# Residual of images 0 and 1 added by VectorE to the attention projection, instead of by an identity product on TensorE

## The chip, the core and the metric

One core of a Trainium2 chip runs the whole kernel as one launch. The metric is the device time of that launch in microseconds. All engine names are those of the profile: PE is TensorE (PEld its weight load), DVE VectorE, ACT ScalarE, POOL GpSimd, SP SyncE.

## The reference

A small vision tower on 4 images. Each image gives 256 tokens of 192 numbers and one class token, so 257 rows per image.

```python
h = tok(x, ...)                                   # 3 levels of patches, interpolated, fused
h = concatenate([cls_tok, h], axis=1)
h = h + attn(layernorm(h), w_qkv, w_proj, b_proj) # 8 heads of 24; softmax over 257 keys
h = h + ffn(layernorm(h), router_w, router_b, w1, w2, w3)
```

`ffn` sends each row to the one of 8 experts with the highest router score (192 to 512 to 192, silu gate), and multiplies the result by that score's softmax value. All is float32. The change is in the first `h +`.

## The kernel before, in words

The rows of `h` are kept in tiles of 128 rows on the 128 partitions: tiles 0 and 1 are image 0, 2 and 3 image 1, and so on to 7; tile 8 holds the four class tokens. `h1` (192 columns) is the row before attention and `h1_x` (8 columns) its product with the router weights, so that after attention only the projection's share has to be added to both. They lie side by side in `hx`, 200 columns (`CE`) to a tile, and `wproj_sb` holds the projection's weights and their product with the router's in the same 200 columns.

**The attention loop** (lines 945 to 973 for TensorE, 1205 to 1220 for ScalarE, 600 to 613 for GpSimd, 1549 to 1581 for VectorE) has 16 steps, one for each pair of heads in score order. Each engine walks the same hand-written list, `PLAN` (lines 339 to 361). In each step TensorE computes score products (`scores`, `turned_scores`), VectorE takes row maxima of the first kind from PSUM (`maxes`, L1414), ScalarE takes exponentials of the second kind (`exps`, L1151). `attention(step)` waits for all maxima and exponentials of the steps before (lines 857, 858), and for the queries less their maxima (`qa_ready`, made by `queries_over`, L1434). Between two steps' products TensorE does the tasks of the list: `q`, `k`, `v` (projections to queries, keys, values), `cs` and `ct` (the class token's scores), `nt` (transposing the negated maxima, L820), `pv` (probabilities by values), `pj` (the attention projection with the residual), `rk` (the rank of each row within its expert). `("pj", 0)` is the last task of step 9 and `("pj", 1)` the only one of step 13; images 2 and 3 and the class tokens (b = 4) come after the loop, by hand. Step 10 holds `("lg", 0)`, the choice of experts of image 0, and step 11 `("rk", 0)`.

**PSUM banks.** The list's tasks take banks 5, 6 and 7 in turn (`spare`, line 932). Before a task, TensorE waits until the task three places before it has been read; for `pj` the signal is `rows_ready`.

**The projection of image b** in the kernel before:

- TensorE, `first_residual` (line 883): an identity product that puts `hx` of two tiles, 128x400, into the bank; then `project` (line 889), four products of 128x200 on top of it, in float32, which the profile shows as two passes each.
- VectorE, `second_residual` (line 1446): `bn_stats` of the two tiles from PSUM (L1451), a copy of the 2x8 router columns to `h2_x` (L1454, signals `rows_read`), `bn_aggr` (L1457) and eps (L1459, signals `var2_ready`).
- ScalarE, `keep_rows` (line 1178): after `rows_read`, copies the two tiles' 192 columns, 128x384, from PSUM to `rows` and signals `rows_ready`.
- GpSimd, `row_deviations` (line 568): power -0.5 of the variances (L515). In `send_rows` (line 573) it scatters finished rows to the expert regions in HBM.

**What stands in the queues around image 1's projection.** In step 13 VectorE finishes attention group 4 (L1440 to L1443), takes the maxima, then `class_key_max(7)` (L1428), `class_normed(3)` (L1398, L1401) and `second_residual(1)`. GpSimd computes `over` (L592) from L1428. ScalarE does the step's exponentials, the list's tasks, which are `keep_rows(1)`, and only then `class_key_exps(7)` (L1157) on `over`. TensorE's `attention(14)` follows `project(1)`, and behind it comes `nt` of group 7, which transposes what L1157 wrote. VectorE's `queries_over(7)` (L1434) and `choose(1)` (L1469 on) come after `second_residual(1)`.

**After the loop** come the last projections, ranks and scatters, five keep-warm products on TensorE, and the expert slots: 128 routed rows at a time are read back, normalised, multiplied by the weights of one expert and written out. The weights of the 8 regular slots are loaded during the attention loop.

Of the kernel before, what the change touches and what calls it, by code (L numbers as in the profile page):

```python
# [24 lines left out]
ALU = mybir.AluOpType  # L25
# [13 lines left out]
C = 192  # L39
# [5 lines left out]
G = H // HG  # L45
# [12 lines left out]
ROW = C + 4  # L58
CE = C + E
CX = C + E + H  # L60
REG = (B * S + P - 1) // P * P
MORE = (B * S - 1) // P
SLOTS = E + MORE
# [50 lines left out]
def build(nc, pix0, runs0, pix1, pix2, idx, idx_row, lwt, wft, bf, cls_tok, wqk, wv, wqt, wproj, wpt, rw, rb, wup, w3,  # L114
          consts, grids, interp2, out):
    with ExitStack() as ctx:
# [17 lines left out]
        def sem(name):  # L134
# [8 lines left out]
        k = sb("k", [P, K_END])  # L143
# [8 lines left out]
        wqk_sb = sb("wqk_sb", [KH, 2, 2, G, P])  # L152
        wvx_sb = sb("wvx_sb", [KH, 2, CX])
        wqt_sb = sb("wqt_sb", [P, G, C])
        wproj_sb = sb("wproj_sb", [P, G, CE])
# [9 lines left out]
        run_hot, _ = carve(0, P, 2, SELECTED, P, of=wup_sb)  # L165
# [21 lines left out]
        xn1, _ = carve(0, P, CLS, C, of=xn1_rows)  # L187
        px0b, _ = carve(0, P, HALVES, B, GP, V0, of=xn1_rows)
# [32 lines left out]
        h2_x = sb("h2_x", [P, TILES, E])  # L221
# [14 lines left out]
        rows = sb("rows", [P, TILES, ROW])  # L236
        hx = sb("hx", [P, TILES, CE])
        h1, h1_x = hx[:, :, 0:C], hx[:, :, C:CE]
        rows_i = rows[:, :, :].bitcast(I32)
        stat2 = sb("stat2", [P, LATE, 6])  # L240
# [59 lines left out]
        q_mm, q_ev, k_mm, k_ev, wvx_mm, wvx_ev, cm_ready, h1x_ready, pool_done, xcp_ready, vcls_set = (  # L300
            sem(n) for n in ("q_mm", "q_ev", "k_mm", "k_ev", "wvx_mm", "wvx_ev", "cm_ready", "h1x_ready", "pool_done", "xcp_ready",
                             "vcls_set"))
# [3 lines left out]
        csc_mm, cmax_ready, cexp_ready, cnorm_ready, cp_t, cp_ev, rows_read, rows_ready, top_ready = (  # L306
            sem(n) for n in ("csc_mm", "cmax_ready", "cexp_ready", "cnorm_ready", "cp_t", "cp_ev", "rows_read",
                             "rows_ready", "top_ready"))
# [12 lines left out]
        grids_in, dve_done, h1_ready = (sem(n) for n in ("grids_in", "dve_done", "h1_ready"))  # L321
# [311 lines left out]
        def _(pe):  # L633
            def mm(dst, lhs, rhs, first, last):
                return pe.matmul(dst, lhs, rhs, start=first, stop=last)  # L635
# [47 lines left out]
            for t in range(2):  # L683
                last = pe.transpose(bank[5][0:KH, t * B:(t + 1) * B], xn1c[:, t:C:2], ident[0:B, 0:B])
# [18 lines left out]
            for t in range(2):  # L703
                last = mm(bank[6][0:KH, 300:300 + E], k[0:KH, K_ONE:K_ONE + KH], rw_sb[:, t, :], t == 0, t == 1)
# [5 lines left out]
            for g in range(G2):  # L710
                last = mm(bank[5][0:EMB, 0:B * N2], lwt_sb[:, G1 + g, :], px2t[:, :, g, :], g == 0, g == G2 - 1)
# [20 lines left out]
            for t in range(2):  # L732
                for g in range(G):
                    last = mm(small[0:KH, t * H + g * HG:t * H + (g + 1) * HG], wqt_sb[:, g, t:C:2], k_cls[:, g, :],
                              True, True)
# [8 lines left out]
            for g in range(G1):  # L744
                last = mm(bank[4][0:EMB, 0:B * N1], lwt_sb[:, g, :], px1t[:, :, g, :], g == 0, g == G1 - 1)
# [3 lines left out]
            for pair in range(2):  # L749
                last = mm(bank[3][:, pair * C:(pair + 1) * C], e1[:, pair * P:(pair + 1) * P], wft_sb[:, 1, :], True, True)  # L750
# [15 lines left out]
            for b in range(B):  # L766
# [4 lines left out]
                for half in range(HALVES):  # L771
                    dst = bank[b][:, half * C:(half + 1) * C]
                    mm(dst, tok_l[:, b, half, :], tok_r[:, :], True, False)
                    at = K_I1 + ((b % 2) * HALVES + half) * P
                    last = mm(dst, k[:, at:at + P], f1[:, b // 2, :], False, True)
# [113 lines left out]
            def project(b, dst):  # L889
                if b < B:  # L890
                    pe.wait_ge(ot_ready, G * (b + 1))
                n = HALVES if b < B else 1
                for i in range(n):
                    for g in range(G):
                        lhs, m = (ot[:, b, g, i * P:(i + 1) * P], P) if b < B else (ot[:, :, g, N], B)
                        last = mm(dst[0:m, i * CE:(i + 1) * CE], lhs, wproj_sb[:, g, :], False, (i, g) == (n - 1, G - 1))
                last.then_inc(proj_mm, 1)

            def rank(b, dst):
# [14 lines left out]
            def count(_, dst):  # L914
# [7 lines left out]
            work = {  # L922
                "xt": (turn_tokens, xt1_ev), "v": (values_of, v_ev),
                "q": (lambda n, dst: queries_or_keys("q", n, dst), q_ev),
                "k": (lambda n, dst: queries_or_keys("k", n, dst), k_ev),
                "nt": (turn_maxes, qa_ready),
                "cs": (class_scores, cexp_ready), "ct": (class_turn, cp_ev),
                "pj": (project, rows_ready), "rk": (rank, place_ready),
            }
            last_turns = []  # L930

            def spare(kind, n):

                if len(last_turns) >= len(RING):
                    before, m = last_turns[-len(RING)]
                    pe.wait_ge(work[before][1], m + 1)
                last_turns.append((kind, n))
                if kind == "pj":
                    first_residual(n, SPARE[kind, n])
                work[kind][0](n, SPARE[kind, n])  # L940

# [119 lines left out]
        def _(act):  # L1061
# [21 lines left out]
            for g in range(G):  # L1083
                last = copy(vcls[:, g, :], k[:, K_VD:K_VD + P])
# [93 lines left out]
            def keep_rows(b):  # L1178
                t, n, m = tiles(b)
                act.wait_ge(rows_read, b + 1)  # L1180
                copy(rows[0:m, t:t + n, 0:C],
                     SPARE["pj", b][0:m, 0:n * CE].rearrange("p (i c) -> p i c", i=n)[:, :, 0:C]).then_inc(rows_ready, 1)

            work = {"xt": rows_turned, "v": values_made, "q": queries, "k": keys, "cs": class_exps, "rk": route_exps,
                    "pj": lambda b, _: keep_rows(b)}

            def tasks(plan):
                for kind, n in plan:
# [68 lines left out]
        def _(dve):  # L1257
            done = [0]

            def then(ins):  # L1260

                done[0] += 1
                ins.then_inc(dve_done, 1)
                dve.wait_ge(dve_done, done[0])
# [86 lines left out]
            for t in range(2):  # L1351
                last = dve.scalar_tensor_tensor(out=rwc_sb[:, t, :], in0=bank[6][0:KH, 300:300 + E], scalar=-1.0 / C,
                                                in1=rw_sb[:, t, :], op0=ALU.mult, op1=ALU.add)
# [92 lines left out]
            def second_residual(b, src):  # L1446
                t, n, m = tiles(b)
                dve.wait_ge(proj_mm, b + 1)
                out = src[0:m, 0:n * CE].rearrange("p (i c) -> p i c", i=n)
                for i in range(n):  # L1450
                    last = dve.bn_stats(stat2[0:m, i, :], out[:, i, 0:C])  # L1451
                done[0] += 1
                last.then_inc(dve_done, 1)
                dve.tensor_copy(h2_x[0:m, t:t + n, :], out[:, :, C:CE]).then_inc(rows_read, 1)  # L1454
                dve.wait_ge(dve_done, done[0])
                for i in range(n):
                    last = dve.bn_aggr(rows[0:m, t + i, C:C + 2], stat2[0:m, i, :])  # L1457
                then(last)
                dve.tensor_scalar(vare[0:m, t:t + n], rows[0:m, t:t + n, C + 1], EPS, None, ALU.add)\  # L1459
                   .then_inc(var2_ready, 1)  # L1460
# [79 lines left out]
            def place_with_probs(b, src):  # L1540
# [3 lines left out]
            work = {"nt": queries_over, "cs": class_max, "ct": class_turned,  # L1544
                    "pj": second_residual, "lg": choose, "rk": place_with_probs}
# [184 lines left out]
```

## Time and profile before

| | us |
|---|---|
| median of 3 runs | 195.96 |
| lowest and highest run | 194.4, 196.88 |
| the profiled execution, its own time | 195.34 |
| its span, first to last instruction | 193.4 |
| TensorE busy | 172.1 |
| VectorE busy | 101.5 |
| ScalarE busy | 68.7 |
| GpSimd busy | 52.9 |

Times in the profile are counted from the first instruction. The profiled execution's own time is 1.94 us longer than its span. Names of tiles come without trailing digits (`h_x` is `h2_x`, `stat` is `stat2`), and large buffers that are shared have the name of the whole: `heads` is queries, keys and values, `area` probabilities. Line 635 is the helper through which all products but the transposes go, so a product is known by its operands; L1068 is ScalarE's copy helper.

### The profile page before, as it was taken

The numbers are of one execution on the slowest core, as the hardware profiler recorded it, in microseconds if no ns is written. First come the engines' busy times: TensorE is split into PE (matmuls) and PEld (weight loads), VectorE is DVE, ScalarE is ACT, GpSimd is POOL, SyncE is SP. The second block draws the span as 40 slices with busy tenths as digits, with TensorE's granted clock in tenths as the row PEclk, the third lists the DMA queues.
The fourth block names the chain that finished last, engine by engine and source line by source line (L and its number), as shares of the span: only waits on it lengthen the run. The fifth ranks groups of instructions, "written<-read, shape, count | busy, mean of one in ns | idle before, by whom it ended". The sixth has DMA issues, their size and how long they took to land. (4 is left out here: it accounts for less than half of the span.)

```text
span 193.4 us, 3469 instructions
## 1 busy us (share of the span) xinstructions
PE 172.1 (89%) x1196; PEld 115.5 (60%) x1196; DVE 101.5 (52%) x337; ACT 68.7 (36%) x189; POOL 52.9 (27%) x80
## 2 busy tenths in 40 slices
PE   7999999989979999999998994768899999999830
PEld 3989896777748666667656562413366666655420
DVE  6889345493764666567777477711233333332300
ACT  2130123136456364344555513501233333333300
POOL 6877774141100110011041043620011111111240
PEclk9999999999999999999999998597999999999997
DMA  5971100499999999994010000112214995000000
GB/s 188 279 180 16 6 5 4 134 272 272 256 269 211 244 415 404 412 409 186 3 43 0 3 21 21 64 42 57 51 42 124 371 382 234 14 20 20 20 21 15
DMA packets 18095, 27.71 MB, mean 143 GB/s; under 512 B 2251, under 2 KB 14141, under 8 KB 18074
## 3 DMA queue, kind: packets, MB, share of 16 engines
q1 hardware_dynamic: 16258, 24.68, 42.2%
q0 software_dynamic: 1632, 2.07, 4.0%
q10 hardware_dynamic: 184, 0.69, 1.0%
q8 instruction: 12, 0.20, 0.5%
q14 instruction: 9, 0.07, 0.1%
HBM read 18.51 MB, written 9.11 MB: 143 GB/s over the span
## 5 line engine op out<-in xcount | busy, mean ns | idle before, releaser
L635 PE MATMUL psum<-wup_sb,area 64*128 64x512 f32 (+1 forms) x64 | 26.0, 657 | 0.6 <-ACT area L1068 0.6
L1414 DVE TENSOR_REDUCE nmax<-psum 128x2 f32<-128x512 f32 x32 | 20.4, 685 | 9.3 <-PE psum L635 9.3
L618 POOL DMA_INDIRECT out<-area,y_row x10 | 9.9, 992 | 51.1 <-DVE area L1608 51.1
L509 POOL DMA_INDIRECT area<-pix,idx_sb x22 | 21.4, 971 | 7.2 <-issue 6.0
L1151 ACT ACTIVATE area<-psum 128x512 f32<-128x512 f32 x32 | 17.1, 598 | 15.6 <-PE psum L635 15.6
L1068 ACT ACTIVATE area<-psum 128x256 f32<-128x256 f32 (+5 forms) x26 | 12.8, 494 | 20.4 <-PE psum L980 13.1
L635 PE MATMUL psum<-heads,wqk_sb 96*128 96x257 f32 (+1 forms) x80 | 19.5, 371 | 0.7 <-ACT heads L1068 0.5
L635 PE MATMUL psum<-heads 32*128 32x256 f32 x256 | 18.5, 399 | 0.9 <-DVE nmax L1414 0.7
L1599 DVE TENSOR_TENSOR area<-area,psum 128x512 f32<-128x512 f32 x10 | 6.9, 687 | 23.3 <-ACT area L1229 16.1
L635 PE MATMUL psum<-w_sb,wup_sb 128*128 128x192 f32 x80 | 17.2, 366 | 0.0
L635 PEld LDWEIGHTS psum<-heads,wqk_sb 96*128 96x128 f32 x80 | 12.9, 189 | 6.1 <-issue 4.0
L635 PEld LDWEIGHTS psum<-wup_sb,area 64*128 64x128 f32 (+1 forms) x64 | 8.3, 195 | 12.1 <-issue 11.2
L635 PEld LDWEIGHTS psum<-heads 32*128 32x128 f32 x256 | 11.9, 183 | 5.7 <-issue 5.3
L635 PEld LDWEIGHTS psum<-w_sb,wup_sb 128*128 128x128 f32 x80 | 14.8, 214 | 0.9 <-issue 0.9
L592 POOL TENSOR_TENSOR over<-nm_pad,tok_x 128x8 f32<-128x8 f32 x8 | 1.6, 205 | 40.8 <-DVE nm_pad L1428 40.8
L564 POOL DMA_INDIRECT routed_rows<-rows,pos_i x9 | 8.9, 991 | 12.7 <-DVE rows L1499 8.6
L1229 ACT ACTIVATE area<-psum 128x512 f32<-128x512 f32 x10 | 6.0, 597 | 16.8 <-PE psum L635 16.8
L635 PE MATMUL psum<-w_sb,area 128*128 128x192 f32 x64 | 11.7, 326 | 0.0
L635 PEld LDWEIGHTS psum<-w_sb,area 128*128 128x128 f32 x64 | 10.2, 190 | 0.0
L1293 DVE TENSOR_TENSOR w_sb<-psum,w_sb 128x384 f32<-128x384 f32 x10 | 5.5, 554 | 8.6 <-PE psum L635 8.6
L635 PE MATMUL psum<-heads,area 128*64 128x192 f32 (+2 forms) x64 | 9.0, 471 | 0.7 <-ACT area L1068 0.7
L635 PE MATMUL psum<-area,heads 128*32 128x257 f32 x128 | 9.0, 386 | 0.0
(182 smaller groups left out, 270.6 us busy)
## 6 DMA issues: line engine op xcount, KB each, us to landing
routed_rows<-empty SPq DMA_DIRECT2D x8, 882.0 KB, 13.2
wup_sb<-wup SPq DMA_DIRECT2D x8, 768.0 KB, 14.1
w_sb<-w SPq DMA_DIRECT2D x8, 384.0 KB, 16.0
heads<-wup SPq DMA_DIRECT2D x4, 768.0 KB, 5.1
heads<-w SPq DMA_DIRECT2D x4, 384.0 KB, 5.9
area<-routed_rows SPq DMA_DIRECT2D x8, 98.0 KB, 1.9
k<-consts ACTq DMA_DIRECT2D x1, 660.5 KB
wqk_sb<-wqk SPq DMA_DIRECT2D x1, 384.0 KB, 5.5
```

What stands on the lines that cost most here:

```text
L509: pool.indirect_dma_start(out=dst, out_offset=None, in_=src, in_offset=bass.IndirectOffsetOnAxis(ap=idx_sb[:, col:col + 1].bitcast(U32), a ...
L564: pool.indirect_dma_start(out=scratch, out_offset=bass.IndirectOffsetOnAxis(ap=pos_i[0:n, t:t + 1].bitcast(U32), axis=0), in_=rows[0:n, t, ...
L592: pool.tensor_tensor(over[:, r, :, :], nm_pad[:, r, :, DEN:P:HP], less, ALU.subtract).then_inc(over_ready, 1)
L618: pool.indirect_dma_start(out=out, out_offset=bass.IndirectOffsetOnAxis(ap=y_row[:, i:i + 1], axis=0), in_=y[:, i, :], in_offset=None, bou ...
L635: return pe.matmul(dst, lhs, rhs, start=first, stop=last)
L1068: return act.activation(dst, src, ACT.Copy)
L1151: act.activation(pt[:, h, :, 0:N], T_BANK[head][:, :].rearrange("p (j n) -> p j n", j=HALVES), ACT.Exp).then_inc(pt_ready, 1)
L1229: act.activation(gate[:, :], bank[0][:, :], ACT.Silu).then_inc(gate_ready, 1)
L1293: dve.tensor_tensor(picked, bank[PICK_BANK[j % len(PICK_BANK)]][:, 0:2 * RUN * B * V0] .rearrange("p (i c t) -> p i c t", i=2, t=RUN), pla ...
L1414: dve.tensor_reduce(nmax[:, head // HG % 2, :, head % HG], S_BANK[head][:, :].rearrange("p (i n) -> p i n", i=HALVES), AX_X, ALU.max, nega ...
L1599: dve.tensor_tensor(hid[:, :], gate[:, :], bank[1][:, :], ALU.mult).then_inc(hid_ready, 1)
```

## The change

For images 0 and 1 (`ADDED = 2`) TensorE doesn't issue the identity product, and the projection's first product of each tile starts the accumulation. VectorE adds `h1` to the projection from PSUM into `rows` (128x384) and `h1_x` to the router columns into `h2_x` (128x16), the first signalling `rows_read` and the second `rows_ready`; it waits for the first add and takes the statistics from `rows` in SBUF. ScalarE's `keep_rows` leaves the list, so it stays for images 2 and 3 and the class tokens only.

```diff
--- before.py
+++ after.py
@@ -58,6 +58,7 @@
 ROW = C + 4
 CE = C + E
 CX = C + E + H
+ADDED = 2
 REG = (B * S + P - 1) // P * P
 MORE = (B * S - 1) // P
 SLOTS = E + MORE
@@ -893,7 +894,8 @@
                 for i in range(n):
                     for g in range(G):
                         lhs, m = (ot[:, b, g, i * P:(i + 1) * P], P) if b < B else (ot[:, :, g, N], B)
-                        last = mm(dst[0:m, i * CE:(i + 1) * CE], lhs, wproj_sb[:, g, :], False, (i, g) == (n - 1, G - 1))
+                        last = mm(dst[0:m, i * CE:(i + 1) * CE], lhs, wproj_sb[:, g, :], b < ADDED and g == 0,
+                                  g == G - 1 and (b < ADDED or i == n - 1))
                 last.then_inc(proj_mm, 1)
 
             def rank(b, dst):
@@ -935,7 +937,7 @@
                     before, m = last_turns[-len(RING)]
                     pe.wait_ge(work[before][1], m + 1)
                 last_turns.append((kind, n))
-                if kind == "pj":
+                if kind == "pj" and n >= ADDED:
                     first_residual(n, SPARE[kind, n])
                 work[kind][0](n, SPARE[kind, n])
 
@@ -1181,8 +1183,7 @@
                 copy(rows[0:m, t:t + n, 0:C],
                      SPARE["pj", b][0:m, 0:n * CE].rearrange("p (i c) -> p i c", i=n)[:, :, 0:C]).then_inc(rows_ready, 1)
 
-            work = {"xt": rows_turned, "v": values_made, "q": queries, "k": keys, "cs": class_exps, "rk": route_exps,
-                    "pj": lambda b, _: keep_rows(b)}
+            work = {"xt": rows_turned, "v": values_made, "q": queries, "k": keys, "cs": class_exps, "rk": route_exps}
 
             def tasks(plan):
                 for kind, n in plan:
@@ -1447,12 +1448,23 @@
                 t, n, m = tiles(b)
                 dve.wait_ge(proj_mm, b + 1)
                 out = src[0:m, 0:n * CE].rearrange("p (i c) -> p i c", i=n)
-                for i in range(n):
-                    last = dve.bn_stats(stat2[0:m, i, :], out[:, i, 0:C])
-                done[0] += 1
-                last.then_inc(dve_done, 1)
-                dve.tensor_copy(h2_x[0:m, t:t + n, :], out[:, :, C:CE]).then_inc(rows_read, 1)
-                dve.wait_ge(dve_done, done[0])
+                if b < ADDED:
+                    dve.wait_ge(h1x_ready, 1 + t + n)
+                    dve.tensor_tensor(rows[:, t:t + n, 0:C], out[:, :, 0:C], h1[:, t:t + n, :], ALU.add)\
+                       .then_inc(rows_read, 1)
+                    dve.tensor_tensor(h2_x[:, t:t + n, :], out[:, :, C:CE], h1_x[:, t:t + n, :], ALU.add)\
+                       .then_inc(rows_ready, 1)
+                    dve.wait_ge(rows_read, b + 1)
+                    for i in range(n):
+                        last = dve.bn_stats(stat2[0:m, i, :], rows[:, t + i, 0:C])
+                    then(last)
+                else:
+                    for i in range(n):
+                        last = dve.bn_stats(stat2[0:m, i, :], out[:, i, 0:C])
+                    done[0] += 1
+                    last.then_inc(dve_done, 1)
+                    dve.tensor_copy(h2_x[0:m, t:t + n, :], out[:, :, C:CE]).then_inc(rows_read, 1)
+                    dve.wait_ge(dve_done, done[0])
                 for i in range(n):
                     last = dve.bn_aggr(rows[0:m, t + i, C:C + 2], stat2[0:m, i, :])
                 then(last)
```

## Rows read from the trace of the kernel before

**Rows 1.** Page, part 1: busy us, share of the span and instructions of each engine.

```profile
PE 172.1 (89%) x1196; PEld 115.5 (60%) x1196; DVE 101.5 (52%) x337; ACT 68.7 (36%) x189; POOL 52.9 (27%) x80
```

**Rows 2.** Timeline of step 9; start us, us, engine, line, operation, out<-in, [idle before].

```profile
85.85 0.84 PE L635 MATMUL psum<-hx,k 128*128 128x400 f32 x2
...
86.52 1.51 PE L635 MATMUL psum<-wproj_sb,ot 128*128 128x200 f32 x8
...
88.07 0.63 DVE L1451 BATCH_NORM_STATS2 stat<-psum 128x6 f32<-128x192 f32 x2 [2.52 <-PE psum L635]
...
89.13 1.29 DVE L1414 TENSOR_REDUCE nmax<-psum 128x2 f32<-128x512 f32 x2
```

**Rows 3.** Timeline of steps 11 and 12 and the start of 13.

```profile
92.61 0.45 DVE L1440 STREAM_TRANSPOSE turn<-psum 128x256 f32<-128x256 f32 x1 [0.27 <-PE psum L635]
...
94.15 1.28 DVE L1414 TENSOR_REDUCE nmax<-psum 128x2 f32<-128x512 f32 x2
...
95.69 1.15 PE L635 MATMUL psum<-heads 32*128 32x256 f32 x16 [0.15 <-issue]
...
99.56 0.45 DVE L1440 STREAM_TRANSPOSE turn<-psum 128x256 f32<-128x256 f32 x1 [0.80 <-PE psum L635]
```

**Rows 4.** Timeline of step 13 and what follows it.

```profile
100.48 0.94 PE L635 MATMUL psum<-hx,k 128*128 128x400 f32 x2
...
101.10 1.28 DVE L1414 TENSOR_REDUCE nmax<-psum 128x2 f32<-128x512 f32 x2
...
101.25 1.52 PE L635 MATMUL psum<-wproj_sb,ot 128*128 128x200 f32 x8
...
102.47 0.17 DVE L1428 TENSOR_TENSOR nm_pad<-nmax,tok_x 128x8 f32<-128x8 f32 x1
...
102.70 1.15 PE L635 MATMUL psum<-heads 32*128 32x256 f32 x16
...
102.73 0.20 POOL L592 TENSOR_TENSOR over<-nm_pad,tok_x 128x8 f32<-128x8 f32 x1 [2.89 <-DVE nm_pad L1428]
...
103.00 0.61 DVE L1451 BATCH_NORM_STATS2 stat<-psum 128x6 f32<-128x192 f32 x2
...
103.72 0.49 ACT L1068 ACTIVATE rows<-psum 128x384 f32<-128x384 f32 x1 [1.99 <-DVE h_x L1454]
...
104.11 0.21 ACT L1157 ACTIVATE nm_pad<-over 128x8 f32<-128x8 f32 x1
...
104.21 2.05 ACT L1151 ACTIVATE area<-psum 128x512 f32<-128x512 f32 x4
...
104.46 0.41 PE L820 MATMUL psum<-k,nm_pad 128*128 128x128 f32 x2 [0.62 <-ACT nm_pad L1157]
...
104.91 0.42 DVE L1434 TENSOR_TENSOR heads<-psum,heads 128x256 f32<-128x256 f32 x1 [0.80 <-PE psum L820]
...
106.90 1.15 PE L635 MATMUL psum<-heads 32*128 32x256 f32 x16
```

**Rows 5.** Groups by line and form, VectorE; busy us, mean ns | idle before.

```profile
L1293 DVE TENSOR_TENSOR w_sb<-psum,w_sb 128x384 f32<-128x384 f32 x10 | 5.5, 554 | 8.6 <-PE psum L635 8.6
...
L1379 DVE TENSOR_SCALAR xn_rows<-psum,mv,rstd 128x192 f32<-128x192 f32 x8 | 3.4, 472 | 0.0
...
L1451 DVE BATCH_NORM_STATS2 stat<-psum 4x6 f32<-4x192 f32 x1 | 0.3, 346 | 0.0
...
L1310 DVE BATCH_NORM_STATS2 stat<-cls_x 4x6 f32<-4x192 f32 x1 | 0.3, 342 | 0.0
```

**Rows 6.** Windows: us, then busy (x) of PE, PEld, DVE, ACT, POOL; PEclk, DMA, GB/s.

```profile
102.00:105.00 3.00, 2.38 (x26) 1.58 (x24) 2.04 (x11) 1.28 (x4) 0.92 (x2) 1.00 0.00 0
...
134.00:136.00 2.00, 2.00 (x4) 0.70 (x3) 0.00 (x0) 0.60 (x1) 0.00 (x0) 0.50 0.21 50
```

**Rows 7.** Chain that ended last, in expert slots 0 and 1; start us, us, what.

```profile
131.74 4.71 PE psum L635 x8
...
138.03 2.97 PE psum L635 x8
```

## The prediction

> **What bounds the kernel now.** I read first the busy shares of the page: TensorE is busy for 89% of the span, no other engine for more than 52% [rows 1]. That says whom to ask, not what an edit is worth, so I read the timeline around the two places that the change touches, the projections of images 0 and 1 in steps 9 and 13 of the attention loop, and followed each wait. In these steps the same cycle runs: TensorE computes a step's score products, VectorE takes their maxima (L1414), and the next step's score products, which stand behind a list of other tasks, wait for these maxima. Mostly the tasks last longer and TensorE never waits. Two places are different. Ahead of step 12, the maxima end at 94.15 + 1.28 = 95.43 and the products start at 95.69 after an idle 0.15: VectorE sets the pace there, with 0.26 from its end to TensorE's start [rows 3]. In step 13 the products of the class-key turn (L820) wait 0.62 for ScalarE's exponential (L1157), and ScalarE is late because its queue holds the copy of image 1's rows (103.72, 0.49 long), which in turn waits for VectorE's reads [rows 4]. This second wait is on the chain that ended last.
>
> **TensorE's part.** Each of the two identity products is two passes of 128x400. At image 0 the first starts at 85.85 and the projection behind it at 86.52: 0.67 us go [rows 2]. At image 1 it is 101.25 - 100.48 = 0.77 us [rows 4]. Together 1.44 us, the most that this part could give by itself.
>
> **VectorE's part.** Today it reads PSUM with two statistics (0.63 for both), copies the 16 router columns, aggregates and adds eps: from 88.07 to the maxima behind it at 89.13 this takes 1.06 us [rows 2]. The change puts an add of 128x384 from PSUM and SBUF ahead, and an add of 128x16 in place of the copy of 128x16. The first has an exact counterpart in another stage, 554 ns (L1293) [rows 5]; the small one is like L1428, 0.17 [rows 4], and takes the place of a copy of the same shape, so I cost the exchange at nothing. Statistics that read SBUF instead of PSUM: on 4 rows of 192, L1310 took 342 ns from SBUF and L1451 346 from PSUM, so no change either [rows 5]. The statistics now wait for the big add, which the small add covers, and nothing stands any more between the last statistic and its reader, for which I add 0.1. So VectorE spends x = 0.55 + 0.10 = 0.65 us more per image. Bounds: below, the 256-column add of L1434, 0.42 [rows 4]; above, L1379, the slowest per column from PSUM of the operations over 100 columns, 472 ns for 192 and so 0.94 for 384, plus 0.1: 1.04 [rows 5].
>
> The Trainium skill ("VectorE: DVE Perf Modes", "The TRN2 errata — SBUF-src ops pay a fixed extra latency per instruction") gives VectorE a fixed 58 cycles per instruction from SBUF and 120 from PSUM. By its figures, an estimate, the two statistics would be 0.13 us shorter from SBUF, x would be 0.52 and the time 194.9. The two rows above differ by 4 ns, so this trace doesn't show it for statistics.
>
> **ScalarE's part.** Two copies of 0.49 go. The first one's end is covered: the maxima and the exponentials behind it aren't waited for. The second stands ahead of L1157 and is the one that counts. Its bank is released, for TensorE's ring, by the second add and no longer by ScalarE, earlier than now; the tasks that take that bank are no closer to it.
>
> **Image 0, steps 9 to 12.** TensorE finishes the projection 0.67 earlier, so VectorE, which had been idle, starts at 87.40 and ends at 87.40 + 1.06 + 0.65 = 89.11, where it ended at 89.13. TensorE is 0.67 ahead, VectorE not at all. The queue behind VectorE's residual (maxima, class normalisation, query sums, the choice of experts of image 0) has no idle time until 92.61, where it waits 0.27 for TensorE's values [rows 3]. Only this idle time and the 0.02 can be won: the step's maxima, and so step 12, come 0.94 - x = 0.29 earlier. TensorE's other 0.38 turns into waiting ahead of step 12. Then TensorE leads again: at 99.56 VectorE waits 0.80 for it [rows 3], so nothing more is lost, and all of step 13 starts 0.29 earlier.
>
> **Image 1, step 13.** The maxima end at 101.10 + 1.28 = 102.38, now 102.09; with the 0.26 as above the next attention products can start at 102.35, against 102.70 [rows 4]. TensorE would be there at 102.70 - 0.29 - 0.77 = 101.64. So of the second identity product only 0.06 is won; the rest is a new wait of about 0.7 for L1414. Behind it: these products took TensorE until 104.46 - 0.62 = 103.84, which is 1.14 after their start, so it is free at 103.49. L1157 is ready by then: L1428 at 102.18, GpSimd's L592 0.26 later and 0.20 long, then the exponential of 0.21 with no copy ahead of it, and 0.14 to TensorE, about 103.05 [rows 4]. The wait of 0.62 is gone, and L820 starts at 103.49: 0.29 + 0.06 + 0.62 = 0.97 us earlier, or 1.62 - x for another x.
>
> Does the next attention step (106.90, now 105.93) keep this? It needs ScalarE's four exponentials, 2.05 us; their first input is there after twelve of the sixteen products, some 0.9 after the start, so they end at about 103.25 + 2.05 = 105.30, and with 0.26 that is 0.37 in time. It needs L1434: VectorE's residual starts at 103.00 - 0.29 = 102.71, ends at 104.42, and L1434 (0.42) at 104.84, with 0.83 to spare after the 0.26 [rows 4]. The choice of experts of image 1 stays about where it is, and its first reader is the ranking on TensorE several groups later. After that every stage (ranking, scatters, expert slots) hangs on this chain, and nothing in it is touched. The change issues and moves no DMA and passes none of SyncE's or GpSimd's queue entries, so the gain is carried to the end.
>
> **Sum.** The profiled execution took 195.34 us, 193.4 of span and 1.94 around it. 195.34 - 0.97 = 194.37. The median of the runs shown is 195.96, 0.62 above that execution, so I forecast 195.96 - 0.97 = 195.0. A measurement of this kernel can tell about 2% from no change, that is 3.9 us; 0.97 is far below.
>
> **The clock as an unknown.** TensorE's granted clock was 1.00 in the window with the 0.62 idle, in 102 to 105, and 0.50 from 134 to 136, in the first expert slot, which TensorE enters after its wait for the routing [rows 6]. That is 1.2 in place of 2.4 GHz. The eight products of this slot took 4.71 us where those of the next took 2.97 [rows 7]: 1.74 us. Nothing in the code ties the low stretch to these products, so an earlier arrival by 1 us can put it elsewhere.
>
> **Rivals.**
> (1) The low stretch misses slot 0. For: the keep-warm products end just ahead of the slot, so little decides it. Against: the idle time ahead of the slot is a chain that the change leaves as long as it is. Gain 0.97 + 1.74: 193.2 us.
> (2) ScalarE's copy wasn't what held L1157; GpSimd or a semaphore keeps it there. Then only 0.29 is won: 195.7. Against: GpSimd's L592 began at 102.73, 1.38 ahead of L1157, and only the copy stands between [rows 4].
> (3) Slower, by the clock: the change takes 1.44 us of work from TensorE and puts waits of 0.38 and 0.7 in. If the clock falls there for one stretch such as slot 0's, that costs 1.74 and gives 195.96 - 0.97 + 1.74 = 196.7. It decides as soon as one such stretch covers more than 0.97 us' worth of products. Against: 0.62 idle left 1.00 [rows 6]. The Trainium skill ("TensorE: Matmul & The Clock Gate", "What's actually happening") says that the throttled clock is the default and activity lifts it, which by itself speaks against taking identity products out; by that rule the sum would be this rival's 196.7. The trace so far shows the clock down only around the long idle stretch.
> (4) Slower, by VectorE: image 1's residual starts at 103.00 - (0.94 - x), takes 1.06 + x, then L1434 0.42 and the 0.26 to TensorE: 103.80 + 2x. That is after 106.90, and the kernel slower, from x = 1.55. At x = 2 that is 0.9 late: 196.9. Against: no row gives more than 1.04, and even there 0.58 is won.
>
> **Chances.** Forecast 0.66, (1) 0.13, (2) 0.08, (3) 0.08, (4) 0.05. The bounds of x alone give a gain of 0.58 to 1.20, 194.8 to 195.4. The range reaches to (1) and (3), 193.3 to 196.7, and leaves out (4) and half of (1). Faster by over 2% (under 192.0) needs (1) and more: 0.02. Slower by over 2% (above 199.9): 0.01. Within: 0.97.
>
> **What would show it.** In the changed profile: a DVE add of 128x384 of about 0.55, maxima of step 10 at the same time as now, a wait of about 0.5 (0.38 and the 0.15 of today) ahead of step 12 and one of about 0.7 ahead of the attention products after the second projection, both released by L1414; no wait ahead of L820; ScalarE's L1157 over 1 us earlier; L820 0.97 earlier. I am wrong if the adds take over 0.9, if L820 still waits, if the clock is under 1.00 between 80 and 115, or if slot 0's eight products don't take about 4.7.

## The result and the profile after

| us | before | after |
|---|---|---|
| median, first measurement (4 runs each) | 195.99 | 193.2 |
| ratio, 95% interval | | 0.989 (0.984 to 0.994) |
| median, second measurement (35 and 12 runs) | 195.82 | 194.84 |
| ratio, 95% interval | | 1.000 (0.995 to 1.005) |
| profiled execution, span | 195.34, 193.4 | 193.93, 192.0 |

The ratios leave disturbed runs out on both sides, the medians don't. Both measurements are within 2%. The first median is 0.1 under the forecast's range and 2.8 us below before, the second lies inside it; their intervals don't even overlap. A gain of 1.2 us would be a ratio of 0.994: the first interval ends there, the second lies above it. So whole times don't show an effect of 1 us here. The traces show it stage by stage, to 0.01 us in the attention loop, and everything below is read from them; that the launch as a whole is shorter by as much is not shown.

Lines after the edit are shifted by one (L1414 is L1415, L635 is L636) or two (ScalarE's L1151 and L1157 are L1153 and L1159), and behind 1453 by up to twelve. The timeline of the changed kernel in step 9:

```profile
85.42 1.52 PE L636 MATMUL psum<-wproj_sb,ot 128*128 128x200 f32 x8
...
86.86 1.15 PE L636 MATMUL psum<-heads 32*128 32x256 f32 x16
86.97 0.56 DVE L1453 TENSOR_TENSOR rows<-psum,hx 128x384 f32<-128x384 f32 x1 [1.84 <-PE psum L636]
87.45 0.16 DVE L1455 TENSOR_TENSOR h_x<-psum,hx 128x16 f32<-128x16 f32 x1
87.56 0.62 DVE L1459 BATCH_NORM_STATS2 stat<-rows 128x6 f32<-128x192 f32 x2
...
88.22 0.25 DVE L1469 BATCH_NORM_AGGREGATE rows<-stat 128x2 f32<-128x6 f32 x2
...
88.58 1.28 DVE L1415 TENSOR_REDUCE nmax<-psum 128x2 f32<-128x512 f32 x2
```

TensorE goes from image 0's projection to step 10 at 86.86. The score products of step 9 are the point from which I compare distances; the timelines of the kernel before and of the changed kernel have them at

```profile
81.93 1.15 PE L635 MATMUL psum<-heads 32*128 32x256 f32 x16
```

```profile
81.50 1.15 PE L636 MATMUL psum<-heads 32*128 32x256 f32 x16
```

From there to step 10 it is 5.36, where it was 6.04. The 0.68 of the identity product [rows 2] are there. VectorE's add of 128x384 took 0.56, and from the residual's start to the next maxima it took 88.58 - 86.97 = 1.61, against 1.06: x = 0.55. The maxima are 0.12 nearer to step 9 than they were, 7.08 and 7.20; nearly all of TensorE's lead has been eaten by VectorE.

In steps 11 to 13 the timeline is to be laid beside [rows 3]. In the kernel before, the operation in front of L1440 (92.61) was

```profile
92.17 0.17 DVE L1481 TENSOR_TENSOR chosen<-topi,k 128x16 bf16<-128x16 int32 x1
```

and the changed kernel has

```profile
91.61 0.17 DVE L1493 TENSOR_TENSOR chosen<-topi,k 128x16 bf16<-128x16 int32 x1
91.70 0.44 DVE L1441 STREAM_TRANSPOSE turn<-psum 128x256 f32<-128x256 f32 x1
...
93.24 1.28 DVE L1415 TENSOR_REDUCE nmax<-psum 128x2 f32<-128x512 f32 x2
...
94.78 1.15 PE L636 MATMUL psum<-heads 32*128 32x256 f32 x16 [0.34 <-DVE nmax L1415]
...
98.65 0.45 DVE L1441 STREAM_TRANSPOSE turn<-psum 128x256 f32<-128x256 f32 x1 [0.80 <-PE psum L636]
```

VectorE has no idle time left at 91.70, where it had 0.27, and TensorE waits 0.34 for L1415 ahead of step 12. At 98.65 VectorE waits 0.80 for TensorE, as before to the hundredth: behind step 12 everything is shifted as one piece. To step 12 it is 13.28 us, before 13.76.

The timeline of step 13 and behind it, against [rows 4]:

```profile
99.56 1.62 PE L636 MATMUL psum<-wproj_sb,ot 128*128 128x200 f32 x8
...
100.19 1.28 DVE L1415 TENSOR_REDUCE nmax<-psum 128x2 f32<-128x512 f32 x2
101.56 0.17 DVE L1429 TENSOR_TENSOR nm_pad<-nmax,tok_x 128x8 f32<-128x8 f32 x1
...
101.73 1.15 PE L636 MATMUL psum<-heads 32*128 32x256 f32 x16 [0.54 <-DVE nmax L1415]
101.82 0.20 POOL L593 TENSOR_TENSOR over<-nm_pad,tok_x 128x8 f32<-128x8 f32 x1 [2.89 <-DVE nm_pad L1429]
...
102.05 0.22 ACT L1159 ACTIVATE nm_pad<-over 128x8 f32<-128x8 f32 x1 [1.23 <-POOL over L593]
102.09 0.54 DVE L1453 TENSOR_TENSOR rows<-psum,hx 128x384 f32<-128x384 f32 x1
...
102.80 0.44 PE L821 MATMUL psum<-k,nm_pad 128*128 128x128 f32 x2
102.86 2.07 ACT L1153 ACTIVATE area<-psum 128x512 f32<-128x512 f32 x4 [0.59 <-PE psum L636]
...
103.68 0.42 DVE L1435 TENSOR_TENSOR heads<-psum,heads 128x256 f32<-128x256 f32 x1
...
105.27 1.15 PE L636 MATMUL psum<-heads 32*128 32x256 f32 x16
```

The attention products behind the projection wait 0.54 for L1415; most of the second identity product became this wait. ScalarE's exponential (L1159) follows GpSimd's L593 at once, and L821 has no wait. VectorE's residual runs beside TensorE's products and is over in time: L1435 ends at 104.10, step 15 starts at 105.27.

VectorE's groups by form, the operation added and the two kinds of statistics (mean ns behind the busy us), against [rows 5]:

```profile
L1463 DVE BATCH_NORM_STATS2 stat<-psum 128x6 f32<-128x192 f32 x4 | 1.2, 354 | 1.1 <-PE psum L636 1.1
L1459 DVE BATCH_NORM_STATS2 stat<-rows 128x6 f32<-128x192 f32 x4 | 1.2, 352 | 0.0
L1453 DVE TENSOR_TENSOR rows<-psum,hx 128x384 f32<-128x384 f32 x2 | 1.1, 548 | 1.8 <-PE psum L636 1.8
```

Statistics cost the same from SBUF as from PSUM, 352 and 354 ns.

The windows of the changed kernel (the last three columns are TensorE's granted clock, DMA share, GB/s), and the chain in slots 0 and 1, against [rows 6, 7]:

```profile
80.00:95.00 15.00, 14.66 (x146) 9.81 (x148) 11.48 (x41) 6.81 (x23) 1.70 (x5) 1.00 0.60 241
95.00:105.00 10.00, 9.46 (x118) 6.13 (x114) 7.75 (x26) 5.23 (x12) 3.08 (x5) 1.00 0.07 23
105.00:115.00 10.00, 10.00 (x103) 5.92 (x96) 6.90 (x31) 3.32 (x10) 2.73 (x3) 1.00 0.06 20
```

```profile
130.06 3.06 PE psum L636 x8
...
134.70 2.97 PE psum L636 x8
```

The granted clock is 1.00 in the stretches with both new waits. But slot 0's eight products took 3.06 us and not 4.71.

**Where the 1.4 us of span come from.** The span splits into pieces that can be read off the chain. The last piece is what remains from the end of the last instruction shown to the end of the span.

| us | before | after | difference |
|---|---|---|---|
| start to step 9's score products | 81.93 | 81.50 | -0.43 |
| to step 15's score products | 24.97 | 23.77 | -1.20 |
| to slot 0's first expert product | 24.84 | 24.79 | -0.05 |
| slot 0's eight products | 4.71 | 3.06 | -1.65 |
| to the end of the last instruction | 51.63 | 51.63 | 0.00 |
| to the end of the span | 5.32 | 7.25 | +1.93 |
| span | 193.40 | 192.00 | -1.40 |

Only the second row is a stretch that the change touches. The others have to be explained, and the experiments were made for this.

### The profile page after: what moved, and what is told of

Its sections match the earlier page's. It is cut to its first block and busy times, and to the rows that moved or that the text cites. A ratio compares the mean times of both kernels' runs of the same rounds, so it can differ in the third digit from the quotient of the medians.

```text
span 192.0 us, 3463 instructions
## 1 busy us (share of the span) xinstructions
PE 169.0 (88%) x1192; PEld 114.0 (59%) x1192; DVE 102.4 (53%) x339; ACT 68.2 (36%) x187; POOL 52.8 (27%) x80
## 5 line engine op out<-in xcount | busy, mean ns | idle before, releaser
L1415 DVE TENSOR_REDUCE nmax<-psum 128x2 f32<-128x512 f32 x32 | 20.4, 685 | 9.3 <-PE psum L636 9.3
L636 PE MATMUL psum<-wup_sb,area 64*128 64x512 f32 (+1 forms) x64 | 24.3, 629 | 0.6 <-ACT area L1070 0.6
L1153 ACT ACTIVATE area<-psum 128x512 f32<-128x512 f32 x32 | 17.2, 598 | 17.9 <-PE psum L636 17.9
L636 PE MATMUL psum<-heads,wqk_sb 96*128 96x257 f32 (+1 forms) x80 | 19.5, 371 | 0.6 <-ACT heads L1070 0.5
L636 PE MATMUL psum<-heads 32*128 32x256 f32 x256 | 18.5, 399 | 1.6 <-DVE nmax L1415 1.6
L636 PE MATMUL psum<-w_sb,wup_sb 128*128 128x192 f32 x80 | 16.7, 359 | 0.0
L636 PEld LDWEIGHTS psum<-heads,wqk_sb 96*128 96x128 f32 x80 | 12.9, 189 | 6.1 <-issue 4.0
L636 PEld LDWEIGHTS psum<-heads 32*128 32x128 f32 x256 | 12.0, 183 | 6.5 <-issue 6.1
L636 PEld LDWEIGHTS psum<-w_sb,wup_sb 128*128 128x128 f32 x80 | 14.3, 209 | 0.9 <-issue 0.9
L636 PEld LDWEIGHTS psum<-wup_sb,area 64*128 64x128 f32 (+1 forms) x64 | 7.9, 187 | 11.5 <-issue 10.7
L593 POOL TENSOR_TENSOR over<-nm_pad,tok_x 128x8 f32<-128x8 f32 x8 | 1.6, 203 | 41.0 <-DVE nm_pad L1429 41.0
L636 PE MATMUL psum<-w_sb,area 128*128 128x192 f32 x64 | 11.7, 326 | 0.0
L636 PEld LDWEIGHTS psum<-w_sb,area 128*128 128x128 f32 x64 | 10.2, 190 | 0.0
L636 PE MATMUL psum<-heads,area 128*64 128x192 f32 (+2 forms) x64 | 9.0, 471 | 0.7 <-ACT area L1070 0.7
L636 PE MATMUL psum<-area,heads 128*32 128x257 f32 x128 | 9.0, 386 | 0.0
```

Of the source, the lines that this page charges most:

```text
L1153: act.activation(pt[:, h, :, 0:N], T_BANK[head][:, :].rearrange("p (j n) -> p j n", j=HALVES), ACT.Exp).then_inc(pt_ready, 1)
L1415: dve.tensor_reduce(nmax[:, head // HG % 2, :, head % HG], S_BANK[head][:, :].rearrange("p (i n) -> p i n", i=HALVES), AX_X, ALU.max, nega ...
```

## The experiments

The attention loop repeats so exactly that one execution is enough for it. All distances are from the start of step 9's score products to those of steps 12, 14 and 15.

| kernel | step 12 | step 14 | step 15 | 15 to slot 0 | slot 0 | last piece |
|---|---|---|---|---|---|---|
| before | 13.76 | 20.77 | 24.97 | 24.84 | 4.71 | 5.32 |
| before_again | 13.76 | 20.77 | 24.97 | 24.87 | 3.06 | 5.27 |
| after | 13.28 | 20.23 | 23.77 | 24.79 | 3.06 | 7.25 |
| after_again | 13.27 | 20.22 | 23.76 | 24.79 | 3.06 | 7.11 |
| image0_only | 13.28 | 20.29 | 24.49 | 24.85 | 4.73 | 5.26 |
| image1_only | 13.76 | 20.71 | 24.25 | 24.84 | 3.06 | 5.26 |
| act_order | 13.76 | 20.77 | 24.38 | 24.78 | 3.06 | 7.09 |
| no_identity | 13.09 | 20.04 | 24.29 | 24.88 | 3.06 | 6.26 |
| dve_copies | 13.95 | 20.99 | 24.53 | 24.79 | 4.71 | 7.30 |
| dve_double | 13.87 | 20.82 | 24.36 | 24.84 | 3.06 | 7.28 |
| warm7 | 13.28 | 20.22 | 23.77 | 24.83 | 3.06 | 5.33 |
| before_warm7 | 13.76 | 20.77 | 24.97 | 25.79 | 3.06 | 5.27 |
| image2_too | 13.28 | 20.23 | 23.77 | 24.41 | 3.06 | 6.90 |
| image2_warm7 | 13.27 | 20.22 | 23.76 | 24.69 | 3.06 | 5.39 |

**The two kernels once more.** No edit.

> The changed kernel once more, for its place beside the others. From the start of step 9's score products to those of steps 12, 14 and 15 the kernel before took 13.76, 20.77 and 24.97 us and the changed one 13.28, 20.23 and 23.77. Theory A (three separate gains of 0.48, 0.06 and 0.66 us in the attention loop, and the rest of the measured difference from where the low clock stretch falls): again 13.3, 20.2 and 23.8; slot 0's eight products take anything from 3.0 to 4.7 us; ratio 0.990 to 0.996. Theory B (the change moves the low clock stretch out of slot 0 for good): the same in the loop, slot 0 always 3.0 to 3.1, ratio 0.984 to 0.990.

> The kernel before once more. In the attention loop the same intervals as in its first profile, to steps 12, 14 and 15 13.76, 20.77 and 24.97 us. Theory A (where the low clock stretch falls differs between executions of one kernel): slot 0's eight products 3.06 or 4.7, and the 5.3 us from the last instruction to the end of the span may as well be 7.1. Theory B (the change alone moved the stretch out of slot 0): 4.7 again.

The loop came out the same to 0.01 us in both. after_again's ratio is 1.000 (0.995 to 1.005): theory B's 0.984 to 0.990 is excluded by it, and of theory A's 0.990 to 0.996 only the upper end lies in it. before_again shows that slot 0 varies within one kernel: the chain has no low stretch there any more:

```profile
132.14 3.06 PE psum L635 x8
...
136.78 2.97 PE psum L635 x8
```

3.06 us against 4.71 in the kernel's first profile [rows 7]. Of eleven profiles with five keep-warm products, three have the stretch in slot 0 (before, image0_only, dve_copies). In these three TensorE waited 1.83 to 1.93 us between the keep-warm products and slot 0's transposes, in the eight others 0.84 to 1.61, and this wait too differs within one kernel: 1.93 in before, 0.84 in before_again. So the stretch isn't fixed to the kernel before. None of the five profiles without either identity product has it, and whether it comes there as often stays open.

The last piece is 5.3 in four of the eleven and 6.3 to 7.3 in seven. In all fourteen profiles it is the time that the last scatter of output rows takes to land, plus 3.0 to 3.1: 2.3 + 3.0 in before, 4.2 + 3.05 in after, 3.2 + 3.1 in no_identity. The change doesn't touch this scatter. It is long with the kernel before's products and VectorE work (act_order, 7.09), and short in the changed kernel with two more keep-warm products (warm7, 5.33). But the two profiles of before both have it short, and the two of after both long. One run of after speaks against a lasting difference: its span was 190.2, and the changed kernel's pieces with the shortest start of any profile, 81.44, come to 184.7 at the end of the last instruction, which leaves about 5.5 (an estimate). A part of the change in the last piece isn't excluded by more than this.

**One image at a time.**

```diff
-ADDED = 2
+ADDED = 1              # image0_only; ScalarE keeps keep_rows for images from 1 on
+ADDED = (1,)           # image1_only; "b < ADDED" becomes "b in ADDED"
```

> Image 0 by VectorE, image 1 as in the kernel before. Theory A (VectorE sets step 12, ScalarE's copy holds L820): to steps 12, 14 and 15 13.28, 20.29 and 24.49 us, the wait of 0.6 ahead of L820 still there; time 0.5 us under before, ratio 0.997. Rival C (the identity product's 0.67 us is what is won, wherever it stands): 13.1, 20.1 and 24.3.

> Image 1 by VectorE, image 0 as in the kernel before. Theory A: to step 12 13.76 us as before, to step 14 20.71 (0.06 won, TensorE waits some 0.7 for L1414), to step 15 24.25 (L820 doesn't wait any more); ratio 0.996. Rival C (the 0.77 us of the product are won): to step 14 already 20.0.

Both came out to the hundredth as theory A had them: 13.28, 20.29, 24.49 and 13.76, 20.71, 24.25. Image 0 is worth 0.48 and image 1 0.72, in sum 1.20. The ratios, 0.999 (0.994 to 1.004) and 1.002 (0.997 to 1.006), can't tell either from nothing.

**ScalarE's order alone.**

```diff
@@ kernel before, ScalarE's loop
-                tasks(PLAN[step])
+                if step < STEPS - 3:
+                    tasks(PLAN[step])
                 for n in range(GROUPS):
                     if step == key_step(n):
                         class_key_exps(n)
+                if step == STEPS - 3:
+                    tasks(PLAN[step])
```

> The kernel before, with ScalarE's exponential for the class key (L1157) of step 13 ahead of the copy of image 1's rows; both identity products stay, VectorE does nothing more. Theory A: to steps 12 and 14 as before (13.76, 20.77). L820 doesn't wait, but the copy still holds ScalarE's four exponentials back to their old place, and they end 0.4 ahead of step 15's products: to step 15 24.5 to 24.6, so 0.4 won. Rival C (only less work on TensorE helps): 24.97.

Its timeline:

```profile
103.59 0.22 ACT L1157 ACTIVATE nm_pad<-over 128x8 f32<-128x8 f32 x1 [1.23 <-POOL over L592]
...
104.35 0.49 ACT L1068 ACTIVATE rows<-psum 128x384 f32<-128x384 f32 x1 [0.54 <-DVE h_x L1457]
...
104.40 0.44 PE L820 MATMUL psum<-k,nm_pad 128*128 128x128 f32 x2
...
104.74 2.06 ACT L1151 ACTIVATE area<-psum 128x512 f32<-128x512 f32 x4
...
106.94 0.93 PE L635 MATMUL psum<-heads 32*128 32x256 f32 x11
```

The exponential is no longer behind the copy, and L820 starts 21.84 after step 9, where it was 104.46 - 81.93 = 22.53 [rows 4]. With both identity products still there, 0.59 us are won. I had expected step 15 at 24.5 to 24.6, and it is at 24.38: the four exponentials do end last (104.74 + 2.06 = 106.80), but they start 0.10 nearer to step 9 than before (22.18, and 104.21 - 81.93 = 22.28), and TensorE follows them after 0.14 and not after the 0.26 that I had taken from VectorE. That this order held L820 is shown; rival (2) of the prediction falls.

**TensorE's part alone**, with the rest as before; the residual of images 0 and 1 is left out of the computation, and the projection's first product starts the accumulation as in the changed kernel (that part of the edit isn't shown).

```diff
-                if kind == "pj":
+                if kind == "pj" and n >= ADDED:
                     first_residual(n, SPARE[kind, n])
```

> The kernel before without the identity products of images 0 and 1 and with nothing in their place: it leaves out the residual of these two images, so only TensorE's part of the change is in it. Times from the start of step 9's score products to those of steps 12, 14 and 15 (before 13.76, 20.77, 24.97). Theory A: VectorE's queue is as short as before, so step 12 gets the whole 0.67: 13.1; step 14 waits for L1414: 20.05 to 20.1; L820 still waits 0.6 to 0.7 for ScalarE: 24.3. Rival C (all 1.44 us of products are won): step 14 at 19.3, step 15 at 23.5.

Its timeline:

```profile
95.48 1.15 PE L636 MATMUL psum<-heads 32*128 32x256 f32 x16 [0.16 <-issue]
...
102.43 1.15 PE L636 MATMUL psum<-heads 32*128 32x256 f32 x16 [0.54 <-DVE nmax L1416]
...
104.25 0.41 PE L821 MATMUL psum<-k,nm_pad 128*128 128x128 f32 x2 [0.67 <-ACT nm_pad L1159]
```

Step 12 gets the whole 0.67, since VectorE's queue is not longer. Of the second product's 0.77, 0.06 reach step 14 (20.77 - 20.04 = 0.67 + 0.06), with 0.54 waited for L1416, and L821 still waits 0.67 for ScalarE. So 0.68 of the 1.44 us come through. (Other rows go to other experts here, and more expert slots run; its whole time, 210.89, isn't compared.)

**ScalarE's and VectorE's part alone.**

```diff
@@ changed kernel; TensorE's identity products put back
-                    dve.tensor_tensor(rows[...], out[:, :, 0:C], h1[...], ALU.add)
+                    dve.tensor_copy(rows[...], out[:, :, 0:C])
-                    dve.tensor_tensor(h2_x[...], out[:, :, C:CE], h1_x[...], ALU.add)
+                    dve.tensor_copy(h2_x[...], out[:, :, C:CE])
```

> Identity products kept; VectorE copies the rows of images 0 and 1 from PSUM (128x384 and 128x16) in place of ScalarE, and takes the statistics from SBUF: ScalarE's and VectorE's part of the change without TensorE's. Theory A: the copy costs VectorE about 0.5 us, of which the queue ahead of step 12 hides 0.35: step 12 at 13.9, step 14 at 20.9 to 21.0, no wait ahead of L820, so step 15 at 24.5. Rival C: no gain anywhere, 24.97 or more.

13.95, 20.99, 24.53, as theory A had it. VectorE's longer queue costs 0.19 at step 12 and 0.22 at step 14, and taking the copy from ScalarE gives 0.66 behind it (24.97 - 20.77 = 4.20 before, 3.54 here).

**VectorE's add twice.**

```diff
+                    then(dve.tensor_tensor(rows[...], out[:, :, 0:C], h1[...], ALU.add))
                     dve.tensor_tensor(rows[...], out[:, :, 0:C], h1[...], ALU.add)\
                        .then_inc(rows_read, 1)
```

> The changed kernel with each 128x384 add made twice, the second behind a wait for the first: 0.58 us more on VectorE per image. Theory A: image 0's is paid in full, step 12 at 13.86 and step 14 at 20.8 (after: 13.28, 20.23); image 1's is hidden behind TensorE's step 14 and turn, so step 15 at 24.35 (after: 23.77), 0.58 later and not 1.16. Rival D (VectorE bounds the whole stretch): step 15 at 24.9.

Its timeline:

```profile
96.10 1.15 PE L636 MATMUL psum<-heads 32*128 32x256 f32 x16 [0.94 <-DVE nmax L1415]
...
103.05 1.15 PE L636 MATMUL psum<-heads 32*128 32x256 f32 x16 [0.54 <-DVE nmax L1415]
...
104.13 0.44 PE L821 MATMUL psum<-k,nm_pad 128*128 128x128 f32 x2
...
105.60 0.42 DVE L1435 TENSOR_TENSOR heads<-psum,heads 128x256 f32<-128x256 f32 x1
...
106.59 0.71 PE L636 MATMUL psum<-heads 32*128 32x256 f32 x8
```

TensorE's wait ahead of step 12 is 0.94, where the changed kernel has 0.34: image 0's extra add is paid in full. Image 1's is free; L1435 ends at 106.02, still 0.57 ahead of step 15. In sum 0.59 later, not 1.16. VectorE bounds one place of the stretch, not the stretch.

**More keep-warm products.**

```diff
-            keep_warm(5, bank[4][:, :])
+            keep_warm(7, bank[4][:, :])
```

> The changed kernel with seven keep-warm products of 512 columns ahead of the expert slots, not five, so that they reach closer to slot 0. Theory A (the low clock stretch falls in slot 0 when TensorE's idle time ahead of it weighs enough, in some executions and not in others): slot 0's eight products take 3.0 to 3.1 us here, no chain step is later, and the fast runs are on average 0.5 us shorter than those of the changed kernel. Rival: the stretch comes as before (4.7 in some), no difference; or the last product is still running when slot 0 begins, and it is up to 0.4 later.

> The kernel before with seven keep-warm products, not five. Theory A: slot 0's eight products 3.06, fast runs 0.3 to 0.8 us shorter than those of the kernel before (ratio 0.996 to 0.999), and the loop as it was. Rival: no difference, ratio 1.000.

warm7: ratio 0.992 (0.988 to 0.996), and slot 0 took 3.06; before_warm7: 0.998 (0.992 to 1.004). None of three profiles with seven products has the stretch in slot 0. That fits theory A, and so do the waits ahead of slot 0 in the eleven others (1.83 us and more with the stretch, 1.61 and less without), but at the rate of three in eleven, three without it are no surprise, and seven products are not shown to keep it away. What is shown is what they can cost. The chain of before_warm7, and that of image2_warm7:

```profile
124.57 9.99 PE psum L635 x29
134.56 0.23 PE psum L980 x2
...
135.34 3.06 PE psum L635 x8
```

```profile
120.12 9.32 PE psum L636 x29
129.44 0.23 PE psum L981 x2
```

The 29 products, of which 14 are the keep-warm passes, run up to slot 0's transposes: TensorE is what the slot waits for, no longer the rows' DMA. From step 15 to slot 0 before_warm7 took 25.79 in place of 24.87, 0.9 lost; warm7 lost nothing, 24.83 against 24.79. The five products last 6.16 to 7.31 us and the seven 8.13 to 9.29, as the low clock covers fewer or more of them: in before_warm7 the granted clock was 0.50 from 125 to 131, in warm7 it was back at 1.00 at 128. I had reckoned with one duration.

**The next image.**

```diff
-ADDED = 2
+ADDED = 3
-            first_residual(2, SPARE["pj", 2])
             route_exps(1, None)
-            keep_rows(2)
```

> The changed kernel with image 2's residual by VectorE as well. Theory A: step 15 as in the changed kernel (23.77). Behind it TensorE has 0.8 us less to do, but its last values wait for ScalarE's exponentials of step 15, which now end last: 0.3 us won, so from step 15's score products to slot 0's first product 24.5 (after: 24.79). VectorE's 0.55 is hidden in the 1.11 that it waits for image 3's projection. Rival: VectorE's add is not hidden: 25.0 or more.

> Images 0 to 2 by VectorE and seven keep-warm products: the candidate for the best version. Theory A: 1.2 + 0.3 us in the loop and its end, and no low stretch in slot 0: ratio to before 0.988 to 0.992, slot 0's products 3.06. Rival: nothing beyond warm7's 0.992.

From step 15 to slot 0 image2_too took 24.41, against 24.79: 0.38 won, with TensorE waiting 0.37 for ScalarE's exponentials ahead of the last values. image2_warm7's ratio is 0.994 (0.990 to 0.999); its keep-warm products took 0.28 of the 0.38 back (24.69). It is below the kernel before, but not told apart from warm7's 0.992. By the stages image2_too without more keep-warm products is the shortest, 1.6 us in the loop and behind it; its whole time was measured once, 196.2, and says nothing about this.

## Why the prediction was right, and where it was off

- **The mechanism** was right in both images: VectorE sets step 12, L1415 takes the place of the second identity product, the ScalarE copy held L820, and VectorE's own add is hidden in step 13. The traces put the gain at 1.20 us and not 0.97.
- **x**: 0.55, not 0.65. The 0.1 that I added for the last statistic's end is there: from the statistics to the aggregation behind them it is 88.22 - 87.56 = 0.66, against 0.55 to the operation behind them before. What I had too long is the add. Its row lasts 0.56, but the small add starts 0.48 after it: it holds VectorE's queue for 0.08 less than its row. The small add costs 0.11 where the copy cost 0.12, and behind the aggregation 0.03 fell away. These are the rows of the kernel before:

```profile
88.62 0.16 DVE L1454 COPY h_x<-psum 128x16 f32<-128x16 f32 x1
88.74 0.25 DVE L1457 BATCH_NORM_AGGREGATE rows<-stat 128x2 f32<-128x6 f32 x2
```

- **Room ahead of step 12**: 0.29 forecast, 0.48 measured. 0.10 is the error of x. The other 0.09 is a mistake in reading, the same as with the add: the idle time of 0.27 counts from the end of the operation in front, but here VectorE's next operation started before that end. L1441 now starts 0.09 after L1493, which lasts 0.17, where the same two lay 92.61 - 92.17 = 0.44 apart. So the room was 0.35, and with both errors the wait ahead of step 12 is 0.34, not 0.5. With 0.35 the expected 13.9 of dve_copies (13.95 measured) and 13.86 of dve_double (13.87) came out too.
- **Step 13**: 0.06 forecast, 0.06 measured. TensorE's wait is 0.54, not 0.7: the projection's products took 1.62 in place of 1.52, and the wait counts from their end, while without one the next products start 0.07 before it (102.70 against 101.25 + 1.52).
- **L820**: 0.62 forecast, and 0.66 between steps 14 and 15 measured. act_order and dve_copies isolate it.
- **The clock in the loop** (rival 3): 1.00 from 80 to 115. The waits of 0.34, 0.54 and, in dve_double, 0.94 left it there. Behind the loop it fell to 0.50, in after from 118 to 125, when TensorE had waited 1.30 us for VectorE and stood in a wait of 2.63. The Trainium skill ("TensorE: Matmul & The Clock Gate", "What's actually happening") says that the throttled clock is the default and activity lifts it. This trace agrees around these long waits; in four other profiles the clock was low ahead of the loop with TensorE busy (last section), which goes against it, and there the measurement decides. Taking the identity products out didn't bring the low clock into the loop, and rival (3)'s 196.7 did not come.
- **ScalarE's copy** (rival 2): it did hold L1157, and act_order excludes the rival.
- **VectorE as bound** (rival 4): excluded by dve_double, where x was 1.14 and 0.61 us of the gain were still there.
- **Slot 0**: the step that failed. I had named a slot 0 of about 4.7 us as a mark of a right prediction, since the chain that leads to it stays as long as it is. It took 3.06. TensorE's wait ahead of the slot, 1.93 us in before, is 1.51 in after, but also 0.84 in before_again, and the slot is at 3.06 there too: it varies between executions of one kernel.
- **The last piece**, 5.3 or about 7 us, I had not seen at all. In the profiled pair slot 0 gave 1.65 us and the last piece took 1.93, beside the loop's 1.20 and 0.48 from the start and from behind the loop; that they nearly cancel is chance.
- **The whole time.** The first median, 193.2, is rival (1)'s number, and its profile has rival (1)'s slot 0; but the same profile lost more at the end than it won there, so the number isn't shown to have rival (1)'s cause. The second pair of medians differs by 0.98, nearly the forecast's 0.97, with a ratio of 1.000. Both are luck and confirm nothing. What parts make up the difference of the medians can't be told without traces of those runs.

## What to carry to other kernels

A product removed from the busiest engine is worth what the next engine's queue leaves of it: here 0.67 + 0.77 us of TensorE gave 0.68 by themselves, and 0.54 with VectorE's add in place. Nearly as much, 0.59, came from one operation that stood in front of a needed one in ScalarE's queue, and a change of order alone wins it; from step 15 to slot 0 it lost nothing (24.78). An operation's cost to its queue is the distance to the next start, not the length of its row: here 0.48 for a row of 0.56. When the effect is smaller than the spread of the runs, cut the span at fixed products and compare pieces: the loop repeated to 0.01 us while whole times of one kernel went from 193 to 204.

## What was not expected of the hardware

The end of the span lies 5.3 to 5.4 us behind the last instruction shown in seven of the fourteen profiles, and 6.3 to 7.3 in the others, with no instruction of the kernel in it. The difference is the landing of the last scatter, 2.3 us from its issue in the seven and 3.2 to 4.3 in the others. The time from the first instruction to step 9 was 81.4 to 82.6 in ten profiles, with a granted clock of 1.00 all the way, and 84.3 to 84.6 in four (after_again, warm7, before_warm7, image2_too), where the granted clock was 0.79 to 0.87 between 15 and 25 us, with TensorE busy throughout. There the low stretch explains a part: in after_again the two groups of products that it covers took 2.63 and 1.66 us, against 1.55 and 1.15 in after, 1.6 of the 2.9 us. With slot 0's 1.65 us these make nearly all the spread of the profiled spans, apart from no_identity's extra slots. What decides when a scatter lands late and where the low stretches fall stays open.
